# Attention and mixture of experts on one core: where the first weights are staged and the second tables turned

### What is the reference?

```python
x = x + xattn(_layernorm(x), ctx, ctx, ...)       # 16 heads of 16
h = _layernorm(x)
router_logits = sigmoid(h @ gate_w + gate_b)
expert_values, expert_indices = top_k(router_logits, k=2)
expert_values = expert_values / sum(expert_values)
...
# for each token: sum over its two experts of value * (silu(h@wg[e]) * (h@wu[e])) @ wd[e]
return x + mlp(h, shared_wg, shared_wu, shared_wd) + expert_weighted
```

### What was edited?

`stage` of tiles 0 and 1 moves from tile step 0 of VectorE's program to the end of attention slot 135, the last before the tile steps begin; it gets the wait for the experts' weights there. The last attention slots that follow, and the later tiles, are as before. For the second part, TensorE's `turn_tables` goes from tile step 28 to 31 and `spread_repeated` from 32 to 37; VectorE's `turn_step` pieces go from steps 30 to 37 to steps 33 to 40, and `finish_kept` from steps 38 to 43 to steps 42 to 47.

```diff
             normalise_x(first_batch)
 
+            experts_read = []
+
+            def stage(i):
+
+                if i.number == 0:
+                    dve.wait_ge(w_in2, (2 * E + 2) * 16)
+                if i.number in TILE0:
+                    dve.wait_ge(S["tables_kept"], 2 * TILE0.index(i.number) + 2)
+                place = i.offset % TURN
+                if place == 0:
+                    words = read_registers(mybir.EngineType.DVE, turn_tab[0:1, bass.ds(i.number // TURN * 2, 2)],
+                                           E ** DIGITS - 1)
+                    experts_read[:] = [(word >> DIGIT_BITS * n) & (E - 1) for word in words for n in range(DIGITS)]
+                e = experts_read[place]
+                after(dve, S["ge_made"], i.before(4))
+                v.tensor_copy(now_gu[i.slot4].rearrange("p c n -> p (c n)"),
+                              eg_sb[:, bass.ds(e, 1), :, :].rearrange("p a c n -> p (a c n)"))
+                after(dve, S["ye_made"], i.before(6))
+                v.tensor_copy(now_d[i.number % 6], ed_sb[:, bass.ds(e, 1), :].rearrange("p a n -> p (a n)")
+                              ).then_inc(S["staged"], 1)
+
             def step(i):
...
                     for n in range(3):
                         turn_step(0, 3 * (i.number - BATCHES - 4) + n)
+                if i.number == DRAIN - 1:
+                    for n in range(2):
+                        stage(Batch(0, n, TILES, TURN))
...
-            experts_read = []
-
-            def stage(i):
...
             def tile_step(i):
                 t = i.before(1)
-                if i.number == 0:
-                    stage(i)
                 if i.slot4 == 0 and i.exists():
                     which(i)
-                if i.before(-1).exists():
+                if i.number and i.before(-1).exists():
                     stage(i.before(-1))
...
-                if 0 <= i.number - EARLY - TABLE_STEPS - 4 <= DIGITS + 3:
-                    turn_step(1, i.number - EARLY - TABLE_STEPS - 4)
-                if 0 <= i.number - EARLY - TABLE_STEPS - DIGITS - 8 < 6:
-                    finish_kept(i.number - EARLY - TABLE_STEPS - DIGITS - 8)
+                if 0 <= i.number - EARLY - TABLE_STEPS - 7 <= DIGITS + 3:
+                    turn_step(1, i.number - EARLY - TABLE_STEPS - 7)
+                if 0 <= i.number - EARLY - TABLE_STEPS - DIGITS - 12 < 6:
+                    finish_kept(i.number - EARLY - TABLE_STEPS - DIGITS - 12)
...
-                if i.number == EARLY + TABLE_STEPS + 2:
+                if i.number == EARLY + TABLE_STEPS + 5:
                     turn_tables(1)
-                if i.number == EARLY + TABLE_STEPS + 6:
+                if i.number == EARLY + TABLE_STEPS + 11:
                     spread_repeated(1)
```

### What did one profiled run look like?

How to read it: one execution, slowest core, us unless ns; L and a number is a source line. 1 busy time by engine, 2 the same in 40 slices (tenths; PEclk the granted TensorE clock), 3 DMA queues, 4 the chain that set the end, 5 groups by cost and what they waited for, 6 DMA issues and landing times.

```text
span 1781.1 us, 60533 instructions
## 1 busy us (share of the span) xinstructions
PE 1721.1 (97%) x18460; PEld 1326.9 (74%) x18460; DVE 1516.5 (85%) x6256; ACT 1089.7 (61%) x2658; POOL 895.5 (50%) x1608
## 2 busy tenths in 40 slices
PE   6899999999999999999999997999999999999988
PEld 3567666666666666666666665889999989999977
DVE  5789899998999999999999987777777778888878
ACT  2465666656565565666656653555555567777777
POOL 3255565555555555555555554756666552222310
PEclk9999999999999999999999999999999999999999
DMA  7766677777777777777676642545555568888878
GB/s 202 182 183 187 185 198 211 200 197 205 208 193 212 188 208 207 190 195 191 178 188 190 170 135 88 173 151 167 165 164 168 164 198 262 265 266 264 278 256 274
DMA packets 237541, 352.08 MB, mean 198 GB/s; under 512 B 32035, under 2 KB 187044, under 8 KB 229028
## 3 DMA queue, kind: packets, MB, share of 16 engines
q1 hardware_dynamic: 211108, 276.61, 56.2%
q0 software_dynamic: 26112, 71.60, 11.7%
HBM read 196.79 MB, written 151.29 MB: 195 GB/s over the span
## 4 chain that ended last, share of the span: by engine, by line
PE 86%; DVE 7%; issue 3%; DVEq 1%; DMA 1%; ACT 1%; POOL 0%; SPq 0%; POOLq 0%; ACTq 0%
PE b L1227 49%; PE ps_s L1227 23%; PE b L1307 3%; PE ps_s L1414 3%; PE b L1271 2%; DVE neg_max L867 2%; PE b L1293 1%; PE b L1445 1%; PE ps_s L1302 1%; PE b L1298 1%; DVEq L395 1%; DVE k_room L1172 1%; DVE xn_t L1165 1%; DMA q_room<-halves 1%; DVE v_room L1121 1%
## 5 line engine op out<-in xcount | busy, mean ns | idle before, releaser
L663 POOL DMA_INDIRECT expert_out<-probs,dest x288 | 282.4, 981 | 306.7 <-ACT probs L679 168.5
L587 POOL TENSOR_TENSOR mv<-ve,minus_half 128x1 f32<-128x1 f32 x256 | 142.7, 557 | 367.0 <-DVE ve L837 367.0
L1227 PE MATMUL ps_s<-xn_t,probs 128*128 128x128 f32 x2304 | 305.4, 276 | 4.6 <-DVE v_room L1121 4.6
L867 DVE TENSOR_REDUCE neg_max<-ps_s 128x8 f32<-128x1024 f32 x256 | 300.3, 1215 | 5.7 <-PE ps_s L1227 5.7
L601 POOL DMA_INDIRECT expert_in<-xn,slot_int x256 | 261.3, 1021 | 71.5 <-issue 70.7
L693 ACT ACTIVATE probs<-ps_s 128x1024 f32<-128x1024 f32 x256 | 248.1, 1021 | 70.8 <-PE ps_s L1227 70.8
L1227 PEld LDWEIGHTS ps_s<-xn_t,probs 128*128 128x128 f32 x2304 | 280.8, 192 | 4.9 <-issue 4.8
L1227 PE MATMUL b<-v_room,k_room 128*128 128x256 f32 x576 | 176.8, 389 | 6.1 <-DVE k_room L1172 2.4
L1118 DVE COPY probs<-eg_sb 128x512 f32 x288 | 126.4, 439 | 45.0 <-PE ps_s L1227 31.5
L762 ACT ACTIVATE xn_t<-ps_s 128x128 f32<-128x128 f32 x288 | 79.8, 277 | 133.9 <-PE ps_s L1227 133.9
L679 ACT ACTIVATE probs<-b 128x256 f32<-128x256 f32 x288 | 110.3, 383 | 78.4 <-PE b L1227 74.9
(11 more groups left out here) (176 smaller groups left out, 3907.2 us busy)
## 6 DMA issues: line engine op xcount, KB each, us to landing
x_all<-expert_in SPq DMA_DIRECT2D x288, 129.0 KB, 2.3
k_room<-halves SPq DMA_DIRECT2D x128, 256.0 KB, 4.2
q_room<-halves SPq DMA_DIRECT2D x128, 256.0 KB, 4.0
q_room<-expert_out SPq DMA_DIRECT2D x64, 512.0 KB, 5.3
halves<-qk_hi SPq DMA_DIRECT2D x192, 128.0 KB
x_all<-in_x SPq DMA_DIRECT2D x128, 128.0 KB, 3.8
c_t<-in_ctx_t SPq DMA_DIRECT2D x32, 512.0 KB, 5.0
halves<-qk_lo SPq DMA_DIRECT2D x128, 128.0 KB
```

What stands on the lines that cost most here:

```text
L587: g.tensor_tensor(target[b.slot][:, 2:3], source[b.slot][:], minus_half[:], ALU.pow).then_inc(done, 1)
L663: g.indirect_dma_start(ys_dram[:, :], bass.IndirectOffsetOnAxis(ap=dest[four_of(d).slot4][:, d.slot4:d.slot4 + 1], axis=0), ye[d.slot8], N ...
L867: v.tensor_reduce(neg_max[s.slot][:, pair:pair + 2, :], ps_s[:, pair:pair + 2, :].rearrange("p r (c t) -> p r c t", c=HC), axis=AX.X, op=A ...
L1227: return t.matmul(dst, left, right, start=first, stop=last, skip_group_check=shared)
```

### How fast was the old version?

| what | value |
|---|---|
| median of 3 runs | 1783.73 us (1783.16 to 1786.61) |
| the profiled execution's own time | 1782.87 us |
| its span | 1781.1 us |
| PE (TensorE matmul) busy | 1721.1 us, 97% |
| DVE (VectorE) busy | 1516.5 us, 85% |
| ACT (ScalarE) busy | 1089.7 us, 61% |
| POOL (GpSimd) busy | 895.5 us, 50% |
| chain that ended last | PE 86%, DVE 7%, issue 3% |

### What did the forecast say?

TensorE, 97% busy, was taken to set the time and pass savings on: 1.8 us (tile 0 earlier) + 0.5 (shorter stand) + 2.6 (tables) = 4.9 us saved, giving 1778.8 us, between 1775.8 and 1782.0.

### Faster or slower?

About level: a run takes 0.2% less time than it did.

The changed kernel took 1780.91 us (median; 1778.88 to 1782.48) beside 1784.00 us for the kernel before (1782.80 to 1786.61): ratio 0.998, 95% interval 0.9971 to 0.999, which is 3.6 us less by the ratio, with 1.8 to 5.2 us as its interval.

What follows compares the result with a forecast made beforehand.

Steps and rivals of the forecast that it cites:

- the term for the crossing from attention to experts: Between attention and tile 0: 1.8 us saved by an earlier tile 0, and 0.5 us by a shorter stand.
- the term for the tables: At the second part's table matmuls: TensorE's waits of 1.08 and 1.92 us vanish, register read stays; 2.6 us saved.
- The earlier start of tile 0: At the crossing: ScalarE's copy of the turned tokens releases tile 0 at about 1099.2 instead of 1100.64 us, or earlier.
- That this start is worth its 1.8 us, and that a shorter stand saves another 0.5 us of slow clock: At the crossing: 1.8 us saved; half a microsecond more from tile 0's first product (2.05 us against tile 1's 1.06).
- The stands at the second part's tables are removed whole: Tables turned three and five steps later are long done; waits of 1.08 and 1.92 us go, register read stays; 2.6 us.
- The moved reciprocals of the routing weights cost there what they cost now: In the second part's later tile steps: the reciprocals move along with the tables at unchanged cost, so no term.
- The rival forecast: Staging delays VectorE's last attention step, tile 0 starts no earlier, tables open larger stands: 1786 us; no separate chance given.

### Why was the prediction right in the sum and wrong at the crossing?

The main cause of the measured 3.1 us (1784.00 to 1780.91 us) is the later turning of the second part's tables: with that alone the kernel went from 1781.89 to 1777.90 us, ratio 0.9974. The earlier staging of the first two tiles' weights brought nothing: with that alone the kernel took 1783.77 us beside the same 1781.89 us, ratio 1.001 with an interval of 1.0001 to 1.0019. The forecast of 1778.8 us had the direction and its range held 1780.91 us, but in part by luck: the term for the crossing from attention to experts was too large and of the wrong sign, the term for the tables too small, and the two errors partly cancelled.

Below, a stand is a time in which TensorE waits without work; a tile's first and second product are its two groups of matmuls on TensorE; and places in a trace are counted from the end of attention, the start of the last products of the probabilities.

**The earlier start of tile 0: right.** The prediction had ScalarE's copy of the turned tokens release tile 0's first product in place of VectorE's copy of the weights, some 1.8 us earlier. So it is: TensorE's stand fell from 4.64 to 2.35 us, the releaser changed as forecast, and the product began 2.28 us earlier (6.41 in place of 8.69 us). It gained more than forecast: VectorE's last attention step slid by 1.14 us and not by 1.6 us, and the first of ScalarE's two copies sufficed (the product began at 1099.04 us, the two copies ended at 1099.26 us).

**That this start is worth its 1.8 us, and that a shorter stand saves another 0.5 us of slow clock: wrong.** This is the step that failed. The granted clock fell to 0.50 (1.2 GHz) about 1.7 us after TensorE's last work in both kernels, so the shorter stand did not avoid it, and it came back later, not sooner: 10.24 us at half clock in place of 6.82 us. Tile 1's first product took 1.91 us in place of 1.06 us, and the products of the output projection and of the router, which lie between, 2.07 and 1.01 us in place of 1.56 and 0.60 us. These three groups alone took 1.77 us more. Tile 0's second product came at 15.52 us in place of 15.63 us: of 2.28 us 0.11 were left, and at the second product of tile 24 the changed kernel was 0.47 us behind. The trace with the staging alone moved has the same 10.24 us, that with the tables alone moved the 6.82 us of before. The mean granted clock over whole executions, 0.9932 before and 0.9920 with the staging alone moved, points the same way; but it counts slow stretches anywhere in an execution, and single executions range over 0.991 to 0.995 and 0.990 to 0.994, so the longer time at half clock at this crossing rests on two traces of each kind.

That the clock is the cause, and not the chain of VectorE and ScalarE, was shown by filling the stand of the changed kernel: with 16 further products of no use there the clock stayed at 1.00 and tile 0's first product took 1.06 us. It began 1.06 us later than in the change, yet tile 0's second product came at 12.77 us in place of 15.52 us. The kernel took 1776.16 us beside 1781.89 us before, ratio 0.9964 (0.995 to 0.9978) against the change's 0.998 (0.9971 to 0.999); these intervals overlap a little, so it is the trace that decides. The Trainium skill, "TensorE: Matmul & The Clock Gate", in "HAM oscillation — how this bites in real kernels", tells of a matmul kernel that waits for data in each round of its loop and starts the next round on a slowed clock; the trace agrees as to the slow start, with 0.50 granted when tile 0's first product began, after a stand of 2.35 us.

What remains open: why the earlier start holds the clock down longer. And with the staging alone moved, the trace accounts for 0.6 us of loss (689.79 against 689.15 us from the end of attention to the end of the span), the medians for 1.9 us; the interval, 0.2 to 3.4 us, holds both.

**The stands at the second part's tables are removed whole: right, and too small.** The prediction took 2.6 us from stands of 1.08 and 1.92 us, less a part for VectorE's register read of the experts' numbers. Both stands are gone. The pace of the tiles shows more than the stands: the steps with the two groups of table matmuls lost 1.88 and 2.38 us before against the undisturbed 1.55 us, and lose 0.72 and 0.22 us now, 3.3 us won where 3.0 us were idle; what the other 0.3 us are stays open. The register read, which the prediction left in place, costs TensorE nothing any more: VectorE idles 1.06 us for it just after the first table matmuls, and the tiles behind them keep the pace of 1.55 us.

**The moved reciprocals of the routing weights cost there what they cost now: nearly right.** From the second product of tile 37 to that of tile 48 the kernel before took 19.67 us, the changed one 19.22 us: 0.45 us less. With that the tables make some 3.8 us. The trace with the tables alone moved has it at tile 48 (96.96 against 100.76 us) and still at the end of the span (685.34 against 689.15 us): TensorE passed it on undiminished, as the prediction said. No run moved the turning without the reciprocals, so the division into 3.3 and 0.45 us rests on the pace of the tiles.

**The sum.** Forecast: 2.3 us at the crossing and 2.6 us at the tables, 4.9 us. In the traces of before and of the change: 0.5 us lost at the crossing and 3.8 us won at the tables, of which 3.1 us reach the end of the span (689.15 to 686.07 us). **The rival forecast**, 1786 us, had tile 0 start no earlier and new stands at the tables; neither happened; that the crossing gained nothing came about by another way.

### What carries over to other kernels?

Where TensorE stands between two stages, price the stand by what the clock does after it and not by its idle time alone: read the granted clock across the stand and look at where the second and third product behind it end. An earlier start was worth nothing here, while 16 useless products in the stand that was left brought tile 0's second product 2.75 us forward and the whole kernel, by the ratios, some 2.8 us. So a stand that can't be closed may be worth filling, ahead of the wait and into room that is overwritten. A piece that one engine made in one step and TensorE used in the next cost a stand of 1.08 and one of 1.92 us; with four and three steps between them TensorE stood at neither, the result was not needed sooner, and the gain was more than the stands' idle time.

### What did the runs show of the hardware?

At the crossing from attention to experts the granted clock fell from 1.00 to 0.50 about 1.7 to 2.2 us into TensorE's stand in the four traces that left it unfilled. It came back after 10.24 us in the two with the staging moved, where the stand lasted 2.35 us, and after 6.82 us in the two without, where it lasted 4.64 and 4.30 us. With the stand filled by useless products it stayed at 1.00. The same eight matmul instructions, a tile's first product, took 1.06 us at full clock and 2.05 to 2.08 us at half.
